# A multiply of the gated state moved from VectorE to GpSimd, and the second norm's squares and scales taken apart

### What does this kernel compute?

```python
h = rmsnorm(x, norm1_w)                       # x: (2048, 1024) per sequence
local = causal_depthwise_conv(h, conv_w)      # 7 taps
decay = clip(sigmoid(h @ Wdecay + bdecay), 0.05, 0.95)
gate = sigmoid(h @ Wgate + bgate)
updates = gate * h
cumdecay = exp(cumsum(log(decay), axis=1))
shifted = concatenate([ones, cumdecay[:, :-1]], axis=1)
state = cumsum(updates / maximum(shifted, 1e-7), axis=1) * cumdecay * state_scale
mem = (h @ Wk) @ M.T @ Wmem * mem_scale
mixed = x + concatenate([local, state, mem], axis=-1) @ Wc + bc
h2 = rmsnorm(mixed, norm2_w)
ff = silu(h2 @ Wg) * (h2 @ Wup) @ Wdown
return mixed + ff
```

### Which lines change?

GpSimd multiplies gate by rows for all eight channels of a block (new function `gated`); VectorE waits for the product ahead of its third operation instead of making it. GpSimd's casts, next-block root (`block_rstd`), and the roots of the second norm now stand behind these multiplies in its order, but for the root of the last tile of a block, which stands behind the next block's first multiply. ScalarE's `normed2` is split into `square` and `scale`; the last tile's pair moves behind the next block's first sigmoids, and other work stands between the first square and its scale. The small gate weights use another semaphore.

```diff
@@ gpsimd
+            def gated(F, c):
+                N = F * DC + c
+                w.wait_ge(sig_ready, 2 * N + 2)
+                pool.tensor_tensor(gt[c % 2][:], gt[c % 2][:], hT[:, c, HP:], ALU.mult).then_inc(gated_ready, 1)
+
+            def second_rstd(G):
+                w.wait_ge(sq_ready, G + 1)
+                own.step(pool.tensor_scalar_add(SQc[:, G:G + 1], SQc[:, G:G + 1], D * 1e-6))
+                own.sync()
+                pool.tensor_tensor(R2c[:, G:G + 1], SQc[:, G:G + 1], neghalf[:, 0:1],
+                                   ALU.pow).then_inc(r2_ready, 1)
+
             block_rstd(0)
             halo(0)
             for F in range(NB):
+                gated(F, 0)
+                if F:
+                    second_rstd(F * TPF - 1)
+                for c in range(1, DC):
+                    gated(F, c)
                 if F:
                     w.wait_ge(halo_ready, F + 1)
                     for r in range((F - 1) * 5, min(F * 5, NCH)):
                         cast_chunk(r)
                 if F + 1 < NB:
                     block_rstd(F + 1)
                     halo(F + 1)
-                for G in range(F * TPF, (F + 1) * TPF):
-                    w.wait_ge(sq_ready, G + 1)
-                    own.step(pool.tensor_scalar_add(SQc[:, G:G + 1], SQc[:, G:G + 1], D * 1e-6))
-                    own.sync()
-                    pool.tensor_tensor(R2c[:, G:G + 1], SQc[:, G:G + 1], neghalf[:, 0:1],
-                                       ALU.pow).then_inc(r2_ready, 1)
+                for tt in range(TPF - 1):
+                    second_rstd(F * TPF + tt)
+            second_rstd(NT - 1)
@@ vector, decay(F, c)
                 own.step(v.tensor_scalar(dk[z][:, 1:], dk[z][:, 1:], 0.95, 0.05, ALU.min, ALU.max))
-                own.step(v.tensor_mul(gt[z][:], gt[z][:], hT[:, c, HP:]))
                 own.sync()
                 own.step(v.tensor_tensor_scan(cd[z][:], dk[z][:], zerosF[:], carA[:, c:c + 1], ALU.mult, ALU.add))
                 own.sync()
+                w.wait_ge(gated_ready, N + 1)
                 own.step(v.scalar_tensor_tensor(gt[z][:], cd[z][:, 0:FT], 1.0, gt[z][:], ALU.min, ALU.mult))
@@ scalar
                     s.activation(gt[z][:], bank(2 * z + 1), AF.Sigmoid, bias=bg_c[:, c:c + 1]).then_inc(sig_ready, 1)
+                    if F and c == 0:
+                        square(F * TPF - 1)
+                        scale(F * TPF - 1)
@@
                 scaled_state(F, 7)
+                square(F * TPF)
                 if F + 1 < NB:
                     normed(F + 1)
-                normed2(F * TPF)
+                scale(F * TPF)
+                square(F * TPF + 1)
                 if F + 1 < NB:
                     take_x(F + 1)
-                for tt in range(1, TPF):
-                    normed2(F * TPF + tt)
+                scale(F * TPF + 1)
+                square(F * TPF + 2)
+                scale(F * TPF + 2)
+            square(NT - 1)
+            scale(NT - 1)
```

More of the change, by code:

```diff
@@ L316, in build @@
         pool_own = sem("pool_own"); dve_own = sem("dve_own"); act_own = sem("act_own")
-        eye_in = sem("eye_in"); cols_in = sem("cols_in"); consts_in = sem("consts_in"); gateW_in = sem("gateW_in"); route_in = sem("route_in")
+        eye_in = sem("eye_in"); cols_in = sem("cols_in"); consts_in = sem("consts_in"); route_in = sem("route_in")
         dve_setup = sem("dve_setup"); eye_ready = sem("eye_ready"); diag_ready = sem("diag_ready")
@@ L327, in build @@
         xT_acc = sem("xT_acc"); hT_ready = sem("hT_ready")
-        zz_acc = sem("zz_acc"); sig_ready = sem("sig_ready"); scan_ready = sem("scan_ready")
+        zz_acc = sem("zz_acc"); sig_ready = sem("sig_ready"); gated_ready = sem("gated_ready"); scan_ready = sem("scan_ready")
         st_ready = sem("st_ready"); conv_acc = sem("conv_acc"); loc_ready = sem("loc_ready")
@@ L598, in gpsimd_program @@
             pool.dma_start(out=Wc2V[:], in_=kcn(Wc[D:2 * D, :])).then_inc(wc_in, 16)
-            pool.dma_start(out=gateW_b[:], in_=kcn(gateW)).then_inc(gateW_in, 16)
+            pool.dma_start(out=gateW_b[:], in_=kcn(gateW)).then_inc(route_in, 16)
             pool.dma_start(out=tri[:], in_=tri_i).then_inc(route_in, 16)
@@ L883, in logits @@
             def logits(b):
-                w.wait_ge(gateW_in, 16)
+                w.wait_ge(route_in, 80)
                 w.wait_ge(xnT_ready, DC * (b + 1))
@@ L894, in rank @@
                 w.wait_ge(picks_ready, s + 1)
-                w.wait_ge(route_in, 64)
+                w.wait_ge(route_in, 80)
                 for k, tab in enumerate((tri, ones_p)):
@@ L1481, in scaled_state, with square @@
                 s.activation(stT[:, c], st_f[c % 2][:], AF.Identity, scale=sscol[:]).then_inc(st_ready, 1)
-            def normed2(G):
+            def square(G):
                 for hh in range(2):
@@ L1491, in normed2, with scale @@
                 s.activation(h2[:, tt], xr[:, G % 8], AF.Square, accum_out=SQc[:, G:G + 1]).then_inc(sq_ready, 1)
+            def scale(G):
+                tt = G % TPF
                 w.wait_ge(r2_ready, G + 1)
```

### Where does the old version spend its time?

The page is one execution under the profiler, slowest core; times in us unless marked ns, Lnnn a source line. Parts: engine busy times, 40 slices in busy tenths (PEclk is TensorE's granted clock), DMA queues, the critical chain, the costliest instruction groups (busy, mean ns, idle before and its releaser), DMA issues.

```text
span 2614.8 us, 37693 instructions; the slowest of 8 cores (2598.1 to 2614.8 us)
## 1 busy us (share of the span) xinstructions
PE 2457.5 (94%) x13098; PEld 1133.1 (43%) x13098; DVE 1100.5 (42%) x1773; ACT 738.0 (28%) x1182; POOL 455.1 (17%) x711
## 2 busy tenths in 40 slices
PE   3999999999999999999999999999999899999974
PEld 1444444444444444444444444444444355444421
DVE  3577666676221413315133242441332232145558
ACT  2544545544210111201102011011120344444422
POOL 2011111110100201101102011010110144444423
PEclk9999999999999999999999999999999999999986
DMA  9597987604863795996978978885674744579988
GB/s 188 96 144 132 152 144 146 126 31 136 199 197 145 242 240 194 250 222 209 233 220 245 205 238 218 232 272 214 234 266 178 257 145 158 174 251 303 284 266 296
DMA packets 186372, 528.42 MB, mean 202 GB/s; under 512 B 50631, under 2 KB 94279, under 8 KB 157520
## 3 DMA queue, kind: packets, MB, share of 16 engines
q1 hardware_dynamic: 99328, 355.09, 42.2%
q0 software_dynamic: 85424, 168.69, 31.1%
q10 hardware_dynamic: 1440, 2.24, 0.2%
HBM read 463.41 MB, written 161.48 MB: 239 GB/s over the span
## 4 chain that ended last, share of the span: by engine, by line
PE 78%; DVE 7%; DMA 6%; issue 4%; ACT 3%; SPq 1%; POOL 1%; DVEq 0%; another core or an unknown queue 0%; ACTq 0%; POOLq 0%
PE pp L926 33%; PE pp L947 17%; PE pp L869 10%; PE pp L1060 4%; PE pp L1036 4%; PE pp L836 3%; DVE cd L1154 2%; DVE st_f L1161 2%; PE pp L974 1%; DMA xo<-y 1%; DMA xoL<-y 1%; PE pp L1018 1%; PE pp L767 1%; DMA xs<-scr_xnT 1%; DVE gt L1152 1%
## 5 line engine op out<-in xcount | busy, mean ns | idle before, releaser
L926 PE MATMUL pp<-h2Tin,ring 128*128 128x512 bf16 x4096 | 890.0, 380 | 5.8 <-DVE h2Tin L1238 3.7
L926 PEld LDWEIGHTS pp<-h2Tin,ring 128*128 128x128 bf16 x4096 | 401.0, 98 | 490.3 <-issue 11.6
L1562 ACT ACTIVATE slu<-pp 128x512 f32<-128x512 f32 x256 | 152.9, 597 | 1038.2 <-PE pp L926 1038.2
L947 PE MATMUL pp<-ring,gT 128*128 128x512 bf16 x2048 | 443.4, 379 | 0.0
L1371 DVE TENSOR_TENSOR gT<-slu,pp 128x512 bf16<-128x512 f32 x256 | 176.0, 688 | 556.4 <-PE pp L926 546.7
L947 PEld LDWEIGHTS pp<-ring,gT 128*128 128x128 bf16 x2048 | 199.8, 98 | 239.8
L1385 DVE TENSOR_TENSOR zb<-zb,pp 128x512 f32<-128x512 f32 x64 | 44.0, 688 | 374.4 <-PE pp L947 374.4
L683 POOL TENSOR_SCALAR rz<-mvz 128x1 f32<-128x1 f32 x32 | 7.1, 221 | 910.0 <-DVE mvz L1213 909.9
L1060 PE MATMUL pp<-page,hgT 128*128 x624 | 149.3, 383 | 9.5 <-ACT yev L1605 7.4
L1036 PE MATMUL pp<-page,xgT 128*128 x624 | 150.6, 385 | 0.0
L869 PE MATMUL pp<-Wc1V,locT 128*128 128x512 bf16 x512 | 126.9, 405 | 20.1 <-ACT kT L1522 19.0
(11 more groups left out here) (204 smaller groups left out, 2474.4 us busy)
## 6 DMA issues: line engine op xcount, KB each, us to landing
ring<-scr_w SPq DMA_DIRECT2D x192, 1024.0 KB, 7.8
xr<-x SPq DMA_DIRECT2D x32, 512.0 KB, 7.6
scr_mix<-xr SPq DMA_DIRECT2D x32, 512.0 KB, 3.2
zb<-scr_mix POOLq DMA_DIRECT2D x32, 512.0 KB, 13.3
xb<-x POOLq DMA_DIRECT2D x32, 512.0 KB, 9.7
scr_e<-W POOLq DMA_DIRECT2D x16, 1024.0 KB, 58.1
y<-zb POOLq DMA_DIRECT2D x32, 512.0 KB, 6.3
page<-scr_e SPq DMA_DIRECT2D x16, 1024.0 KB, 11.1
```

Of the source, the lines that this page charges most:

```text
L926: i = pe.matmul(bank(2 * (fc % 2) + kind), wv[:, kc, (fc % 4) * P:(fc % 4 + 1) * P], src[:, kc, :], start=(kc == 0), stop=(kc == DC - 1))
L947: i = pe.matmul(bank(4 + tt), gT[:, 8 * q + fc, tt * P:(tt + 1) * P], wv[:, fc, :], start=(q == 0 and fc == 0), stop=(q == 3 and fc == 7))
L1562: s.activation(slu[fc % 2][:], bank(2 * (fc % 2)), AF.Silu).then_inc(silu_ready, 1)
```

### How long did it take before?

| what | value |
|---|---|
| median of 3 runs | 2632.24 us (2628.56 to 2666.71) |
| the profiled execution's own time | 2616.33 us |
| its span, slowest of 8 cores | 2614.8 us (the others 2598.1 to 2610.3) |
| TensorE busy | 2457.5 us, 94% |
| VectorE busy | 1100.5 us, 42% |
| ScalarE busy | 738.0 us, 28% |
| GpSimd busy | 455.1 us, 17% |
| TensorE busy from 206.0 to 281.3 us, one mixer block | 73.01 of 75.3 us |
| the same for VectorE, ScalarE, GpSimd | 52.22, 38.33, 12.12 us |
| chain that ended last | PE 78%, DVE 7%, DMA 6%, issue 4%, ACT 3% |

### Did it help?

Slower: a run takes 0.58% more time than it did.

The changed kernel took 2647.16 us in the median of 20 runs, the kernel before 2629.98 us in 20 runs beside it; the ratio is 1.0058, its 95% interval 1.0034 to 1.0082. That is about 15 us more (0.0058 x 2630), within 2% and clear of noise. All ratios are of undisturbed executions, while a median of few runs can hold disturbed ones, in which the cores of one die ran some per cent longer at a lower clock.

The account below looks back on a forecast made before the run. TensorE, busy 94% of the span, was taken to set the pace. 2632 us plus 58 for late casts less 11 of gain gave 2679, taken as 2674 for faster-draining casts; range 2638 to 2700.

Parts of the forecast that it names:

- 58 of cost: TensorE's stalls behind late casts: 17 us in block 2, 32 in block 3, 5 in block 5, 4 of slow matmuls.
- 11 of gain: Mixer blocks: VectorE's lighter channel and earlier first sigmoids return about half of at best 21 us.
- 5 of allowance: Weight casts may drain faster while TensorE stands, so 2674 us was taken instead of 2679.
- Main cause: On GpSimd's one queue, casts follow the eighth multiply, ahead of the next block's first rsqrt; TensorE's transposes come late: +58 us.
- the strongest way to the other side: Casts' waits, no longer beside loads of x, shrink under 12 us of slack; the multiply overlaps fully: 2612 us.
- 37 less 3.4: Block 3's late transposes: at most 37 us, less 3.4 us this wait costs already, said to be 32.
- best case of 21: VectorE saves 0.68 us per channel and first sigmoids come 3.4 us earlier: 3 us in seven blocks.
- the wait for k: TensorE stands 2.3 to 3.5 us before each block's combine, because VectorE needs 4.88 us per channel, TensorE 4.33.
- the expected collision: GpSimd's multiply, estimated at 1.3 us, and VectorE's scans hold each other up, leaving half the gain, about -11 us.

### Why was the prediction right in its direction and wrong in its size?

The forecast was 42 us more, 58 of cost less 11 of gain less 5 of allowance; measured are 15 more, about 33 of cost less 18 of gain.

**Main cause: right.** The forecast said that the casts, issued late in a block ahead of the next block's root, would make TensorE wait. They do: the change is slower because GpSimd's weight casts now stand between a block's eighth multiply and the next block's root. At three casts GpSimd stands still for 25.2, 43.4 and 9.5 us on the slowest core, until the casts issued just before have landed (the last of them 25.7, 44.2 and 10.0 us after its issue), so the root, the normalized rows and TensorE's transposes are late: gaps of 13.7 and 31.5 us on that core, 23 to 45 us in all on the eight cores. Delaying the casts alone, with one wait added to the kernel before, made the kernel slower by 1.19% (interval 0.98 to 1.40), 31 us. Spreading the casts so that each of the three is the first of its block, with the rest of the change kept, removed every gap at the transposes, and the kernel was 0.68% faster than before (0.46 to 0.89).

**The size of the stalls: the step that failed.** The forecast put the late casts at +58 us: 17 us of waiting in block 2, 32 in block 3, 5 in block 5, and 4 of slow matmuls behind. They cost 31 to 33 us: 31 with the delay alone added to the kernel before, and 33 (give or take 8) as the difference of the changed kernel, 0.58% above before, and the one with spread casts, 0.68% below, 1.26% of 2620 us. (That difference holds the 3 us that block 3's cast cost the kernel before, whose block from there lasted 78.5 us for 75.4; the forecast's 58 does not.) Two errors made the term too large.

- The waits of GpSimd were taken over from one core of the kernel before: 29.5, 48.5 and 17.9 us. Over its eight cores they were 27.5 to 31.3, 44.8 to 48.8 and 14.5 to 19.8 us; in the changed kernel they are 16.1 to 25.5, 30.3 to 43.4 and 7.8 to 15.2 us. The forecast had allowed 5 us for faster casts, because TensorE would stand, but in block 2 it stood only for the last 2.7 of the 25.2 us. The trace shows something else: before, the two casts of block 2 ran beside 3.0 MB of other transfers (loads of x and stores of h), and now beside 0.5 MB. The forecast had named this as the strongest way to the other side; no run tried it alone. So TensorE's gaps on the slowest core are 13.7 and 31.5 us and none in block 5, and its transposes behind them take 2.6 us more: 48 us in all.
- That one core was taken for the time of all. TensorE's gaps at the transposes are 23.0 to 45.2 us on the eight cores, 37 in the mean, and the feed-forward stage starts at 667.6 to 695.0 us (659.5 to 663.5 before). With the casts delayed alone the gaps are 22.4 to 36.7 us, 31 in the mean, and the cost is 31 us. The slowest core's time moved by about the mean gap and not by the longest; why was not tried. (The profiled pair, 2645.2 and 2614.8 us, is 30 us apart and no measure of the change: that execution of the kernel before, 2616.33 us, was shorter than all 20 timed beside the change, which took 2622.19 us or more.)

The forecast's own working gave 37 less 3.4, 33.6 us, for block 3, which it rounded down to 32; the slowest core of the changed kernel showed 31.5 us there.

**The gain: direction right, owner and size wrong.** The forecast expected 11 us, half of a best case of 21 that counted both VectorE's lighter channel and the earlier sigmoids. With the casts spread the gain is 18 us. ScalarE's order alone, with multiply and casts where they were, gives 0.55% (0.22 to 0.88), 14 us, although a cast in block 3 still costs it 0.4 to 8.7 us. The forecast had put the wait for k down to VectorE's 4.88 us per channel against TensorE's 4.33. With that channel unchanged at 4.88 us the wait is nearly gone, so it was VectorE's late start that mattered: with the last tile's square and scale behind the next block's first sigmoids, VectorE starts 4.5 us into the block instead of 7.3, the combine waits 0.82 us for k instead of 2.3 to 3.5, and the matmuls behind it run at the upper clock. A block (TensorE, combine to combine) takes 71.9 us instead of 75.0 on the slowest cores: 1.5 us of wait and 1.7 us of matmuls at the lower clock.

**The multiply: the expected collision is there, and it eats all.** The forecast expected GpSimd's multiply and VectorE's operations to hold each other up and to take half of the gain. Moving it off VectorE gave no time: with it put back on VectorE, the rest of the change kept, the ratio is 1.0068 (1.0047 to 1.0090) beside 1.0058 for the change. The timelines of VectorE and GpSimd in one channel, before and then after:

```profile
228.35 0.43 DVE L1151 TENSOR_SCALAR dk<-dk 128x512 f32<-128x512 f32 x1
228.69 0.69 DVE L1152 TENSOR_TENSOR gt<-gt,hT 128x512 f32<-128x512 f32 x1
229.48 1.29 DVE L1154 TENSOR_TENSOR_SCAN cd<-dk,carA,zerosF 128x513 f32<-128x513 f32 x1
230.87 0.69 DVE L1156 SCALAR_TENSOR_TENSOR gt<-cd,gt 128x512 f32<-128x512 f32 x1
...
233.23 0.43 DVE L1151 TENSOR_SCALAR dk<-dk 128x512 f32<-128x512 f32 x1
```

```profile
229.30 0.43 DVE L1165 TENSOR_SCALAR dk<-dk 128x512 f32<-128x512 f32 x1
229.83 1.29 DVE L1167 TENSOR_TENSOR_SCAN cd<-dk,carA,zerosF 128x513 f32<-128x513 f32 x1
230.64 1.42 POOL L638 TENSOR_TENSOR gt<-gt,hT 128x512 f32<-128x512 f32 x1 [3.55 <-ACT gt L1530]
231.29 1.32 DVE L1170 SCALAR_TENSOR_TENSOR gt<-cd,gt 128x512 f32<-128x512 f32 x1 [0.17 <-DVE cd L1167]
...
234.27 0.43 DVE L1165 TENSOR_SCALAR dk<-dk 128x512 f32<-128x512 f32 x1
```

A channel took 4.88 us (228.35 to 233.23) and takes 4.97 us (229.30 to 234.27). The third operation, a product of two SBUF tiles, grows from 0.69 to 1.32 us: it starts while GpSimd still multiplies and ends 0.55 us after GpSimd does. With 0.17 us of idle time ahead of it, that gives back the 0.69 us that the multiply had cost. The means over the mixer stage say the same, VectorE's three other operations on these tiles before and then after (mean ns behind the busy time):

```profile
L1161 DVE TENSOR_TENSOR_SCAN st_f<-gt,carC,dk 128x512 f32<-128x512 f32 x63 | 80.9, 1284 | 6.6
L1154 DVE TENSOR_TENSOR_SCAN cd<-dk,carA,zerosF 128x513 f32<-128x513 f32 x62 | 79.8, 1288 | 6.5
L1156 DVE SCALAR_TENSOR_TENSOR gt<-cd,gt 128x512 f32<-128x512 f32 x63 | 43.6, 692 | 6.7
```

```profile
L1167 DVE TENSOR_TENSOR_SCAN cd<-dk,carA,zerosF 128x513 f32<-128x513 f32 x58 | 84.6, 1458 | 6.8 <-DVE dk L1165 0.9
L1175 DVE TENSOR_TENSOR_SCAN st_f<-gt,carC,dk 128x512 f32<-128x512 f32 x58 | 79.8, 1376 | 6.0
L1170 DVE SCALAR_TENSOR_TENSOR gt<-cd,gt 128x512 f32<-128x512 f32 x58 | 63.0, 1087 | 10.1 <-DVE cd L1167 10.1
```

Together they grew by 0.66 us, for the 0.68 us saved. The Trainium skill (SBUF — State Buffer, section "SBUF: two separate sides") says that a VectorE operation with two SBUF inputs and a GpSimd operation that reads SBUF take turns at a shared pair of ports, held for the whole instruction; by that rule, the trace agrees: the product ends after the multiply by less than its own 0.69 us. TensorE's blocks show the price too: 72.6 us with the multiply on GpSimd and 71.9 with it on VectorE, ScalarE's order the same.

### What carries over to other kernels?

An in-order engine that issues transfers is a queue with two kinds of work: before placing anything another engine waits for behind such an issue, look for issues with a long idle time named "issue" in front of them, and deal the transfers so that those fall where the earlier ones have long landed. An elementwise operation moved from VectorE to GpSimd can come back as longer neighbours, as the 0.68 us did here; time the neighbours, not the moved one. A stall read from one core's trace is not yet time of the kernel: read it on every core. When a change has several parts, put each back alone: here one part gave 14 us, one gave nothing, and the side effect of that one cost 31 to 33 us.

### What did the runs show of the hardware beyond what was expected?

- The casts that stood still were the same by number in every kernel that had a stand: chunks 7, 14 and 21 (from 0). Given 70 us after the casts ahead of them, they issued at once. The wait per cast of the same block already issued is 25.2 / 2 = 12.6, 43.4 / 4 = 10.9 and 9.5 us on the slowest core after, and 29.5 / 2 = 14.8, 48.5 / 4 = 12.1 and 17.9 us before. Why it differs between cores (16.1 to 25.5 us for the same two casts) was not tried.
- A gap of 2.3 us ahead of the combine was followed by matmuls at the lower clock (sixteen in 5.30 us), a gap of 1.54 us by none (3.61 us). The gap alone does not settle it: in the kernel before itself, gaps of 2.8 to 3.8 us on two other cores were followed by 3.61 us in blocks 1 to 4, and so were gaps of 2.67 and 2.78 us on one core with the casts late. In no run were the combine's matmuls slow behind a wait for k under 2 us, but in block 0 of the changed kernel two short waits close together, 1.24 and 1.97 us, were followed by 32 matmuls in 8.75 us that took 7.07 us before.
- GpSimd's product of 128x512 took 1.43 us in the mean beside VectorE, for VectorE's 0.68.
